# Side queries first, later casts, and rotation and gate products on GpSimd in a fused attention and expert kernel

**Profiler page.** How to read it: one execution, slowest core, us unless ns; L and a number is a source line. 1 busy time by engine, 2 the same in 40 slices (tenths; PEclk the granted TensorE clock), 3 DMA queues, 4 the chain that set the end, 5 groups by cost and what they waited for, 6 DMA issues and landing times.

```text
span 3567.4 us, 62415 instructions; the slowest of 8 cores (3536.6 to 3567.4 us)
## 1 busy us (share of the span) xinstructions
PE 2697.4 (76%) x14400; PEld 1283.8 (36%) x14400; DVE 1964.2 (55%) x2429; ACT 1777.8 (50%) x3679; POOL 237.6 (7%) x209
## 2 busy tenths in 40 slices
PE   4257677785887877888888778888887777778885
PEld 2134344332343433433334333434343323333332
DVE  4223156564666645667666556566554666766722
ACT  1023322463555545655555556665565555555564
POOL 1000000072000000000000000000000011001001
PEclk8689899997999999999999999999998889989987
DMA  8655422323222223132222222222222121111112
GB/s 146 126 123 137 123 74 93 84 69 55 53 51 53 65 54 89 32 66 53 48 42 69 55 74 38 58 61 57 50 51 50 61 73 66 48 64 52 34 55 79
DMA packets 102555, 243.61 MB, mean 68 GB/s; under 512 B 13764, under 2 KB 63844, under 8 KB 95460
## 3 DMA queue, kind: packets, MB, share of 16 engines
q0 software_dynamic: 18864, 84.42, 14.7%
q1 hardware_dynamic: 83380, 155.19, 13.3%
HBM read 275.73 MB, written 48.38 MB: 91 GB/s over the span
## 4 chain that ended last, share of the span: by engine, by line
PE 56%; DVE 18%; issue 12%; ACT 5%; DMA 5%; POOL 2%; SPq 1%; DVEq 1%; ACTq 0%; POOLq 0%
PE CTX L599 11%; PE AUX L456 11%; PE S L580 10%; DVE MX L644 10%; PE AUX L533 8%; PE AUX L538 4%; PE AUX L551 3%; PE AUX L546 3%; ACT P L912 2%; PE AUX L557 2%; DVE CXB L703 2%; DMA KP<-ST 1%; ACT EO L872 1%; DMA q_d<-ST 1%; POOL XN L1093 1%
## 5 line engine op out<-in xcount | busy, mean ns | idle before, releaser
L644 DVE TENSOR_REDUCE MX<-AUX 128x2 f32<-128x1024 f32 (+3 forms) x1200 | 1338.1, 1137 | 712.6 <-PE AUX L456 524.7
L912 ACT ACTIVATE P<-S 128x512 bf16<-128x512 f32 (+9 forms) x2560 | 1259.2, 534 | 693.7 <-PE S L580 373.5
L599 PE MATMUL CTX<-P,VP 128*128 128x512 bf16 (+9 forms) x2560 | 918.6, 361 | 337.9 <-ACT P L912 174.7
L456 PE MATMUL AUX<-KP,QP 128*128 128x512 bf16 (+3 forms) x2400 | 727.9, 378 | 368.2 <-DVE MX L644 137.4
L580 PE MATMUL S<-QP,KP 128*128 128x512 bf16 (+9 forms) x2560 | 916.8, 362 | 3.7 <-issue 0.6
L599 PEld LDWEIGHTS CTX<-P,VP 128*128 128x128 bf16 x2560 | 254.2, 99 | 697.4 <-issue 519.2
L456 PEld LDWEIGHTS AUX<-KP,QP 128*128 128x128 bf16 x2400 | 190.1, 99 | 751.2 <-issue 706.8
L580 PEld LDWEIGHTS S<-QP,KP 128*128 128x128 bf16 x2560 | 253.7, 99 | 286.2 <-issue 70.0
L533 PE MATMUL AUX<-XT,WK 128*128 128x512 bf16 x768 | 198.9, 408 | 41.3 <-DMA XT<-x0T 37.2
L872 ACT ACTIVATE EO<-AUX,BKQ 128x512 bf16<-128x512 f32 (+1 forms) x168 | 104.7, 674 | 237.2 <-PE AUX L533 231.9
L538 PE MATMUL AUX<-WV,XT 128*128 128x256 bf16 x1536 | 193.2, 281 | 15.8 <-DVE MX L644 7.0
(11 more groups left out here) (93 smaller groups left out, 1778.8 us busy)
## 6 DMA issues: line engine op xcount, KB each, us to landing
XT<-xbf_d SPq DMA_DIRECT2D x44, 1024.0 KB, 5.3
FW<-gu POOLq DMA_DIRECT2D x64, 512.0 KB, 5.2
TAB<-tab SPq DMA_DIRECT2D x48, 384.0 KB, 6.2
FW<-dn POOLq DMA_DIRECT2D x32, 512.0 KB, 5.2
XN<-x SPq DMA_DIRECT2D x32, 512.0 KB, 4.4
out<-XN SPq DMA_DIRECT2D x32, 512.0 KB, 2.9
KP<-ST SPq DMA_DIRECT2D x192, 64.0 KB, 2.0
QP<-q_d SPq DMA_DIRECT2D x32, 260.0 KB
```

Of the source, the lines that this page charges most:

```text
L456: i = e.matmul(aux[:, 512 * hh:512 * hh + cols], qp[:, qbuf(s), h, 128 * qt:128 * (qt + 1)], kp[:, n % NSLOT, h, 0:cols], start=True, stop ...
L599: e.matmul(CTX[:, c0:nq], vp[:, n % NSLOT, kt % 4, VO[h]:VO[h] + 128], P[t % 3][:, c0:nq], start=first, stop=last).then_inc(s_pv, 1)
L644: e.tensor_reduce(mx[:, m, 2 * p:2 * p + 2, qt, c], aux[:, :].rearrange("p (b n) -> p b n", b=2)[:, :, 0:cols], axis=AX.X, op=ALU.max).the ...
L912: e.activation(P[t % 3][:, c0:nq], S2[t % 3][:, c0:nq], AF.Exp, scale=0.125).then_inc(s_exp, 1)
```

**Timings so far.**

| what | us |
|---|---|
| time, median of 3 runs | 3629.66 |
| lowest and highest run | 3573.87, 3736.3 |
| profiled execution, its own time | 3568.95 |
| profiled execution, span of the slowest core (core 1) | 3567.4 |
| spans of the 8 cores | 3536.6 to 3567.4 |
| busy: TensorE (PE), VectorE (DVE), ScalarE (ACT), GpSimd (POOL) | 2697.4, 1964.2, 1777.8, 237.6 |

**Task.**

```python
# x: (8, 4096, 1024); layer 0
x = layernorm(x + attention(x, Wq, bq, Wk, bk, Wv, bv, Wo, bo))   # 16 heads of 64, causal
x = layernorm(x + moe(x, router_indices, routing_weights, gate_up, gate_up_bias, down, down_bias))

def rope_pair(q, k):                    # over the whole row of 1024, before the heads are split
    q_even, q_odd = q[..., ::2], q[..., 1::2]
    q_rot = concatenate([q_even * cos - q_odd * sin, q_even * sin - q_odd * cos])   # k likewise
...
scores = where(causal, -inf, Q @ K.T)
attn = softmax(scores / sqrt(64)) ; ctx = attn @ V ; return ctx @ Wo + bo
...
gate = minimum(gate_up[..., ::2], 7) ; up = clip(gate_up[..., 1::2], -7, 7)
inter = (up + 1) * gate * sigmoid(1.702 * gate)      # 8 experts, 2 per token
```

**Patch.**

- The side queries of a group are projected ahead of its first key chunk, not behind its last one, and their weights and inputs head GpSimd's queue. QP is loaded four slots later after its unit.
- The first row maxima are taken as soon as chunks 2 and 3 are projected.
- The casts of x into DRAM, Wo and bo are loaded later: the first casts wait for the store of key chunk 3, and the others are spread over the first side groups.
- Odd side groups take the chunks in the order 2, 3, 0, 1, so the first two chunks of a group are still in XT and aren't loaded again.
- All rotations but the first five, and the gate products of the experts, run on GpSimd, and EO has two buffers. The bound of `up` takes the +1 with it.
- The sums of the down-projection's bias, on GpSimd before and after, are spread over slots. The partial maxima (MX) are bfloat16, and TABQ lies in a part of HB.

```diff
--- before.py
+++ after.py
@@ -52,16 +52,14 @@
     def kchunk(self, s, c):
-        return 4 * s + c if s < 4 else 40 + c if s >= 28 else 16 + 8 * ((s - 4) // 8) + 7 - c
+        return 4 * s + (c + 2 * (s % 2)) % 4 if s < 4 else 40 + c if s >= 28 else 16 + 8 * ((s - 4) // 8) + 7 - c
...
         if n < 16:
-            out = [Unit("K", n)]
-            if n % 4 == 3:
-                out.append(Unit("Q2", n // 4))
+            out = ([Unit("Q2", n // 4)] if n % 4 == 0 else []) + [Unit("K", n)]
         else:
@@ -128,9 +126,12 @@
+        first = self.s1_side(0)
         for n in range(4):
             alone(self.proj(n))
-        alone(self.s1_side(0) + [Unit("M", 0, 0), Unit("M", 0, 1)])
+            if n >= 2:
+                alone([x for x in first if x.d == n - 2])
+        alone([x for x in first if x.d >= 2] + [Unit("M", 0, 0), Unit("M", 0, 1)])
         for s in range(4):
@@ -231,6 +232,16 @@
+def kept(n):
+
+    return 4 <= n < 16 and n % 4 < 2
+
+
+def xt_loads(n):
+
+    return sum(1 for m in range(4, n + 1) if m % 2 == n % 2 and not kept(m))
+
+
 def qchunk(s):
@@ -663,7 +674,7 @@
-    def dve_rope(e, x):
+    def rotate(e, x):
         r = x.rope
@@ -726,18 +737,18 @@
         e.tensor_scalar(U1, aux[:, 512:768], BGU[:, col + 8:col + 9], 7.0, ALU.add, ALU.min).then_inc(s_gu, 1)
-        e.wait_ge(s_gu, 3 * x.i + 2)
-        e.tensor_scalar(U1, U1, -7.0, None, ALU.max).then_inc(s_gu, 1)
-
-    def dve_glu_tail(e, x):
+
+    def pool_glu(e, x):
+        e.wait_ge(s_gu, 2 * x.i + 2)
+        e.tensor_scalar(U1, U1, -7.0, 1.0, ALU.max, ALU.add).then_inc(s_up, 1)
         e.wait_ge(s_sg, 2 * x.i + 2)
...
             e.wait_ge(s_u, od.find[("D", x.a - 1, 3, 0, 0)].u + 1)
-        e.scalar_tensor_tensor(INTT[:, 256 * x.b:256 * (x.b + 1)], U1, 1.0, GL,
-                               ALU.add, ALU.mult).then_inc(s_int, 1)
+        e.wait_ge(s_up, x.i + 1)
+        e.tensor_tensor(INTT[:, 256 * x.b:256 * (x.b + 1)], U1, GL, ALU.mult).then_inc(s_int, 1)
@@ -814,8 +825,6 @@
                 dve_copy(e, copy_at[k])
-            for x in tail_at.get(k, ()):
-                dve_glu_tail(e, x)
             for x in norm_at.get(k, ()):
@@ -832,7 +841,8 @@
             for x in rope_at.get(k, ()):
-                dve_rope(e, x)
+                if x.rope < 5:
+                    rotate(e, x)
             for x in scale_at.get(k, ()):
@@ -866,10 +876,10 @@
             e.wait_ge(s_u, x.u + 1)
-            if x.rope > 0:
-                e.wait_ge(s_rope, 3 * x.rope - 1)
+            if x.rope > 1:
+                e.wait_ge(s_rope, 3 * x.rope - 4)
             for half in range(2):
-                e.activation(EO[:, nq * half:nq * (half + 1)], aux[:, 512 * half:512 * half + nq], AF.Identity,
+                e.activation(EOS[x.rope % 2][:, nq * half:nq * (half + 1)], aux[:, 512 * half:512 * half + nq], AF.Identity,
                              bias=BKQ[:, col + half:col + half + 1]).then_inc(s_eo, 1)
@@ -1026,35 +1036,56 @@
...
     def pool_program(e):
...
+
         e.wait_ge(s_c, 16 * 12)
+        e.dma_start(WQ[0][:, :], io["wq"][0]).then_inc(s_wq[0], 16)
+        e.dma_start(XQ, io["xqT"]).then_inc(s_xq, 16)
         e.dma_start(WK[0][:, :], io["wk"][0]).then_inc(s_wk[0], 16)
...
         e.dma_start(XT[1][:, :], io["x0T"][1]).then_inc(s_xs[1], 16)
-        e.dma_start(WQ[0][:, :], io["wq"][0]).then_inc(s_wq[0], 16)
-        e.dma_start(XQ, io["xqT"]).then_inc(s_xq, 16)
         for n in range(2, 4):
...
         pool_weights(e, 1)
-        for i in range(4):
-            xcast(i)
-        e.dma_start(FW[:, :], io["wo"]).then_inc(s_wo, 16)
+
+        e.wait_ge(s_kp[3], 64)
+        xcast(0)
+        xcast(1)
         todo = {}
         for i in range(8):
-            todo.setdefault(24 * i + od.begin[0], []).append(("x", i))
+            todo.setdefault(18 * i + 56 + od.begin[0], []).append(("x", i))
+        for i in range(2, 4):
+            todo.setdefault(16 * i - 16 + od.begin[0], []).append(("x0", i))
+        todo.setdefault(48 + od.begin[0], []).append(("wo", 0))
         for wi in range(2, 8):
...
         side = od.find[("O", 3, 1, 0, 0)].slot
-        todo.setdefault(side + 6, []).append(("h1", 0))
+        for i in range(2 * NE):
+            todo.setdefault(side + 8 + 4 * i, []).append(("dnb", i))
         for pc in range(96):
@@ -1063,45 +1094,43 @@
             todo.setdefault(at, []).append(("piece", pc))
-        todo.setdefault(last_d.slot + 1, []).append(("wo", 0))
+        todo.setdefault(last_d.slot + 1, []).append(("wo", 1))
         for k in range(len(od.slots)):
+            for x in rope_at.get(k, ()):
+                if x.rope >= 5:
+                    rotate(e, x)
+            for x in tail_at.get(k, ()):
+                pool_glu(e, x)
             for what, x in todo.get(k, ()):
...
-                    e.wait_ge(s_pv, 24 * x + 1)
+                    e.wait_ge(s_pv, 18 * x + 57)
                     xcast(4 + x)
+                elif what == "x0":
+                    e.wait_ge(s_pv, 16 * x - 15)
+                    xcast(x)
                 elif what == "w":
...
                     pool_piece(e, x)
+                elif what == "dnb":
+                    pool_dnb(e, x // 2, x % 2)
                 elif what == "wo":
-                    e.wait_ge(s_u, last_d.u + 1)
+                    if x:
+                        e.wait_ge(s_u, last_d.u + 1)
+                    else:
+                        e.wait_ge(s_pv, 49)
                     e.dma_start(FW[:, :], io["wo"]).then_inc(s_wo, 16)
...
-        ci = n % 4 if n < 16 else 4 + (n - 16) % 8 if n < 40 else 11 - (n - 40)
+        ci = (n + 2 * (n // 4 % 2)) % 4 if n < 16 else 4 + (n - 16) % 8 if n < 40 else 11 - (n - 40)
         g = wi_of(n) % 4
-        pos = n % 4 if n < 16 else 7 - (n - 16) % 8 if n < 40 else n - 40
-        if n >= 4:
+        pos = ci if n < 16 else 7 - (n - 16) % 8 if n < 40 else n - 40
+        if n >= 4 and not kept(n):
             e.wait_ge(s_xc[ci], 16)
@@ -1164,11 +1193,10 @@
         e.wait_ge(s_c, 16 * 12)
+        e.dma_start(TABQ, io["tabq"][0]).then_inc(s_tabq, 16)
+        e.dma_start(q_d[:, :, 64, :].rearrange("s h c -> (s h) c"), io["zrow"]).then_inc(s_zr, 16)
         sp_x(e, 0)
-        e.dma_start(TABQ[:, :], io["tabq"][0]).then_inc(s_tabq, 16)
         e.dma_start(MASKS, io["masks"]).then_inc(s_mk, 16)
-        e.dma_start(BIASB[:, :], io["bo"][0].partition_broadcast(128)).then_inc(s_bo, 16)
-        e.dma_start(q_d[:, :, 64, :].rearrange("s h c -> (s h) c"), io["zrow"]).then_inc(s_zr, 16)
         todo = {}
@@ -1179,7 +1207,7 @@
             if x.kind == "Q2":
-                at(x.slot + LAG + 2, "q", x.a)
+                at(x.slot + LAG + 6, "q", x.a)
                 if x.a < 3:
```

More of the change, by code:

```diff
@@ L301, in build_program @@
     TAB = [sb(f"TAB{i}", [128, 1536], BF16) for i in range(2)]
-    TABQ = sb("TABQ", [128, 768], BF16)
     P = [sb(f"P{i}", [128, 512], BF16) for i in range(3)]
-    EO = sb("EO", [128, 1024], BF16)
+    EOS = [sb(f"EO{i}", [128, 1024], BF16) for i in range(2)]
     T = sb("T", [128, 1024], BF16)
@@ L320, in build_program @@
     IDENT = sb("IDENT", [128, 128], BF16)
-    MX = sb("MX", [128, 3 * 128], F32)
+    MX = sb("MX", [128, 3 * 128], BF16)
     MZ = sb("MZ", [128, 2 * 8 * 65], BF16)
@@ L335, in build_program @@
     H1 = HB[:, 2048:4096]
+    TABQ = HB[:, 3072:3840]
     BVB, INTT, CXS = HB[:, 2048:3072], HB[:, 2048:4096], HB[:, 2048:4096]
@@ L392, in build_program @@
     s_lse = sem("ln_sum")
-    s_lg = sem("ln_gate")
+    s_lg, s_up = sem("ln_gate"), sem("up_bounded")
     s_xb, s_dt, s_dm = sem("xbias"), sem("down_bias_part"), sem("down_bias")
@@ L420, in pe_bank @@
         elif y.kind == "G":
-            e.wait_ge(s_gu, 3 * y.i + 2)
+            e.wait_ge(s_gu, 2 * y.i + 2)
         elif y.kind == "D":
@@ L433, in pe_x @@
     def pe_x(e, n):
-        if n < 4:
-            e.wait_ge(s_xs[n], 16)
+        if n < 6:
+            e.wait_ge(s_xs[n if n < 4 else n - 2], 16)
         else:
-            e.wait_ge(s_xt[n % 2], 16 * (n // 2 - 1))
+            e.wait_ge(s_xt[n % 2], 16 * xt_loads(n))
     def s1_cols(x):
@@ L687, in dve_rope @@
             e.wait_ge(s_rope, 3 * r)
-        even, odd = (EO[:, nq * i:nq * (i + 1)].unsqueeze(1).to_broadcast([128, 2, nq]) for i in range(2))
+        even, odd = (EOS[r % 2][:, nq * i:nq * (i + 1)].unsqueeze(1).to_broadcast([128, 2, nq]) for i in range(2))
         st2, t2 = (a[:, 0:2 * nq].rearrange("p (a c) -> p a c", a=2) for a in (st, T))
@@ L964, in scalar_program @@
                 if part == 0:
-                    e.wait_ge(s_gu, 3 * x.i + 1)
+                    e.wait_ge(s_gu, 2 * x.i + 1)
                     if x.i > 0:
@@ L1005, in pool_weights @@
             e.wait_ge(s_u, last_unit_of_w(wi - 2).u + 1)
+        e.dma_start(WQ[wi % 2][:, :], io["wq"][g]).then_inc(s_wq[wi % 2], 16)
         e.dma_start(WK[wi % 2][:, :], io["wk"][g]).then_inc(s_wk[wi % 2], 16)
```

(19 more changed lines are left out.)

**Effect.** Change in run time: -3.7%.

The changed kernel takes 3438.08 us, median of 4 runs (3435.07 to 3455.01). The ratio to the kernel before is 0.9633 with a 95% interval of 0.958 to 0.9686, so it is faster by 3.7%. The ratio compares undisturbed executions alone; some executions of the kernel before had all cores of a die at a lower clock and lie higher, which is why its median, 3601.76 us over four runs, stands above its profiled 3568.95 us. The profiled execution after took 3437.69 us, with a span of 3436.1 us on the slowest core (core 4).

The account below looks back on a forecast made before the run. Transfers were taken to bound the opening, TensorE to set the pace from 700 us; 71 - 25 + 25 + 15 + 40 = 126 us less than 3569, about 3445, stated as 3455 us, 8 times in 10 between 3380 and 3560.

Parts of the forecast that it names:

- the opening: Start of the kernel: shorter waits for the key and side-query stores save 71 us, less 25 us given back.
- the boundaries of the side groups: Between side groups: an earlier query unit takes query store and load off the path, 25 us plus 15 us later.
- 71 us off: Opening: waits of 47.3 us for a key store and 23.9 us for the side queries' store shrink to a few microseconds.
- gave back 25 us: Opening: query weights and inputs ahead of the first keys, and casts under the side groups, cost an estimated 25 us.
- full to the third slice: Opening: the kernel is bound by its transfers, with the DMA engines full to the third slice; no separate size.
- forecast at 25 us: Boundary into the next side group: query store and load, 14.5 and 10.7 us, leave the path, saving 25 us.
- forecast at 15 us: Later side-group boundaries: the earlier query unit saves an estimated 15 us more.
- a GpSimd rotation fits: Rotations on GpSimd: 7.1 us each, 560 us in all, fit because keys and queries are made far ahead.
- counter-case: GpSimd passes delay SyncE's stores and loads: 200 us added, about 3645 us; slower by over 2% had chance 0.10.
- VectorE's relief in the main blocks: From 700 us on: moving 79 rotations to GpSimd saves 40 us, a sixth of TensorE's 259 us of waits.
- the gate products at nothing: Gate products on GpSimd: they get longer, with slack in most blocks; no term in the sum.
- named as relief: VectorE: moving rotations also removes its idle waits of 211 us for ScalarE ahead of them.

**Why the time came out near the prediction, and which steps were wrong.**

The change made the kernel 3.7% faster, 3438 us where 3455 was forecast, from a sum of 126 us less: 46 in the opening, 40 at the boundaries of the side groups and 40 in the main blocks. Between the two traces it is 129 us by medians over the cores. The main cause is in two places. The stretch from the start to the end of the first side group (group 0) got 55 us shorter, because the side queries come first and the casts, Wo and bo come later: TensorE's wait for the side queries ahead of the first maxima fell from 64.7 to 8.6 us. The main blocks 6 to 27 take 56 us less, because rotations and gate products left VectorE's queue. Another 16 us come from block 5. That the sum came out is partly luck: the 40 us of the boundaries did not come, and 41 us that were not forecast did, from the gate products (24.9) and block 5 (16.4).

These are TensorE's waits up to the end of group 0 (us in total, times, longest), before, to 273 us, and after, to 217 us:

```profile
PE AUX L456 <- DMA QP<-q_d: 87.2, 2, 64.7
PE AUX L533 <- DMA XT<-x0T: 37.2, 4, 29.7
```

```profile
PE AUX L544 <- DMA HB<-xqT: 26.0, 1, 26.0
PE AUX L467 <- DMA KP<-ST: 19.2, 1, 19.2
...
PE AUX L544 <- DMA XT<-x0T: 13.1, 2, 8.5
PE AUX L544 <- DMA XT<-xbf_d: 8.6, 1, 8.6
PE AUX L467 <- DMA QP<-q_d: 8.6, 1, 8.6
```

The two waits of 87.2 us are 64.7 us in the opening and 22.5 us at the boundary into group 1. The 19.2 us after the change are at that boundary.

**The opening: 46 us forecast (71 less 25 given back), 46 measured in these waits.** The mechanism held, and the sizes were wrong in two terms that cancel. The prediction took 71 us off by adding a key store and a query store of the chain of waits. TensorE's own wait there was 64.7 us and 8.6 are left, so 56 us were gained. It gave back 25 us for inputs and casts that move. The loads ahead of the first projections cost 1.9 us more (37.2 to 39.1), and the wait for a chunk that is read back from the later casts 8.6, so 10.5 us were given back. The prediction called the DMA engines full to the third slice; the page has 8, 6 and 5 tenths there, and full they were from 60 to 120 us, where the key store's 47.3 us lie (window, length, busy us by engine, PEclk, DMA share, GB/s). Before, after, and with the first four casts, Wo and bo issued early again:

```profile
60.00:120.00 60.00, 16.14 (x104) 10.44 (x102) 5.16 (x9) 5.90 (x14) 1.60 (x3) 0.64 1.01 144
```

```profile
60.00:120.00 60.00, 40.70 (x210) 20.38 (x212) 18.81 (x22) 11.43 (x31) 6.89 (x9) 0.80 0.76 118
```

```profile
60.00:120.00 60.00, 24.82 (x114) 11.88 (x114) 7.21 (x8) 5.16 (x12) 3.40 (x7) 0.67 1.02 142
```

Both halves of the change count in the stretch of 55 us: issuing the casts, Wo and bo early again made group 0 end 25.6 us later, and projecting the side queries last again made it end 23.0 us later, 9 of them at the boundary into group 1. The prediction did not separate the two. Their sum, 49 us, and the 9 us that rotations on GpSimd cost in this stretch leave about 15 us of the 64 to other parts or to their interplay. That rest was not tried.

**The boundaries of the side groups: 40 us forecast, about nothing measured.** This step failed. At the boundary into group 1, forecast at 25 us, the wait went from 22.5 to 19.2 us. At the later ones, forecast at 15 us, the waits went from 20.5 us to 29.6, and groups 1 to 3 from 315.9 to 317.4 us. Before, 273 to 590 us, and after, 218 to 539 us:

```profile
PE AUX L456 <- DMA QP<-q_d: 20.5, 2, 14.4
```

```profile
PE AUX L467 <- DMA KP<-ST: 16.8, 2, 12.9
PE AUX L467 <- DMA QP<-q_d: 12.8, 1, 12.8
```

The prediction took the query store and load off the path and did not ask what would end the wait then. The earlier queries do gain there: with the queries last again the wait into group 1 was 28.4 us and groups 1 to 3 took 16.0 us more, 25 us together and not 40. But the next thing a group's maxima wait for is the key store, and the same change put a slower rotation in front of it: on GpSimd three passes take 2.1 us each, 6.4 us in all, against 2.07 us on VectorE. With all rotations back on VectorE the key-store wait into group 1 fell from 19.2 to 11.2 us, the later ones from 16.8 to 1.3 us, and groups 1 to 3 took 18.7 us less. So even then the key store kept 11.2 us at the first boundary (7.5 to 14.2 over the 8 cores). The prediction had said that a GpSimd rotation fits because keys and queries are made far ahead. In the side groups they aren't: TensorE's first maxima of group 1 start at 199.32 us, 0.24 us after the key store has landed. The prediction's counter-case, stores held up behind slow rotations for 200 us in all, shows in the side groups, at 28.1 us.

**VectorE's relief in the main blocks: 40 us forecast for rotations, 56 measured in blocks 6 to 27, for two reasons.** Rotations on VectorE cost these blocks 34.5 us, so that term was mis-sized by little there; with block 5, where rotations on GpSimd cost 11.7 us, and the other main blocks about 27 of the 40 us are left. The prediction put the gate products at nothing (it counted only that they get longer), and they were worth 24.9 us: with them alone back on VectorE the kernel's ratio to the kernel before rose from 0.9633 to 0.9678. The mechanism, time on VectorE ahead of a maximum or a copy, fits most of it. TensorE's waits for maxima and copies in these blocks were 188 us before (93.1 and 95.2), 134 after (66.2 and 67.5), 159 with the rotations back (80.0 and 78.5) and 153 with the gate products back (82.1 and 70.5). Before, VectorE spent 86.9 us on rotations in these blocks (three passes of 42) and 62.1 us on the three gate operations, so each gave back 0.40 us of time for a microsecond taken out of its queue (34.5 / 86.9 and 24.9 / 62.1). The ratios are equal though VectorE also waited 67 us for ScalarE ahead of rotations there, which the prediction named as relief (211 us over the whole kernel; 200.4 of them for ScalarE); that suggests, without showing it, that this wait cost little. These are the lines of those operations in VectorE's groups of the kernel before, 960 to 2794 us (busy us, mean ns, idle before):

```profile
L694 DVE TENSOR_TENSOR ST<-ST,T 128x1024 bf16<-128x1024 bf16 x42 | 29.1, 692 | 4.4
L691 DVE TENSOR_TENSOR ST<-EO,TAB 128x1024 bf16<-128x1024 bf16 x42 | 29.0, 689 | 68.7 <-ACT EO L872 67.4 <-issue 0.9
...
L692 DVE TENSOR_TENSOR T<-EO,TAB 128x1024 bf16<-128x1024 bf16 x42 | 28.8, 685 | 0.0
...
L739 DVE SCALAR_TENSOR_TENSOR HB<-FT 128x256 bf16<-128x256 bf16 x58 | 24.7, 425 | 7.0 <-DVE FT L734 1.7
L734 DVE TENSOR_TENSOR FT<-SG,FT 128x256 bf16<-128x256 f32 x58 | 24.4, 421 | 19.3 <-ACT SG L974 18.5 <-issue 0.3
...
L730 DVE TENSOR_SCALAR FT<-FT 128x256 bf16<-128x256 bf16 x57 | 13.0, 227 | 6.1
```

**Moving all the rotations was worth nothing in sum.** With every rotation back on VectorE and the rest of the change kept, the ratio was 0.9633, the same as with them on GpSimd: 34.5 us lost in blocks 6 to 27, 28.1 us won in the side groups, and 11.7 us won in block 5, where GpSimd also carries the bias sums. With the side groups' rotations alone on VectorE the kernel took 3415.84 us, a ratio of 0.9554: the side groups ended 24.1 us earlier than after the change, and blocks 6 to 27 kept their gain.

**Block 5: not forecast, 16 us.** Before, GpSimd did all 16 sums of the down-projection's bias in a row and issued the first expert pieces behind them, and TensorE waited 27.8 us for the first one. The change spread the sums, and so the pieces went ahead of them. With the pieces alone put behind the sums again block 5 took 19.5 us more. Rotations and gate products on GpSimd cost the same block 11.7 and 7.5 us when each was undone alone; these three don't add up to 16.4, and how they meet in this block was not tried.

**What to carry to other kernels.**

When a wait is taken off a path, look for the wait that ends second, and ask whether the same change lengthens it: here the key store took the place of the query store. Price a move to a slower engine in each stage by itself, by the latency where its result is needed next and by the queue where it isn't; one move won 34.5 us in one stage and lost 28 in another. Where the DMA engines are full, as here from 60 to 120 us, both what is issued and the order in which results are needed count: later loads were worth 25.6 us, and earlier queries 23.0. And a sum that comes out is no proof of its terms: here two sizes cancelled in one stage, and gains that were not forecast stood in for 40 us that did not come.

**What the runs showed of the hardware.**

GpSimd took 2.12 to 2.13 us for a two-input pass over 128x1024 bfloat16, 10% less than its 2.36 us for float32 sums of that shape. The Trainium skill, "GPSIMD Engine Reference", section "Instruction dispatch", gives about 2.5 cycles an element for two inputs; at the 1.2 GHz of its section "Specifications" an estimate is 1024 x 2.5 / 1.2 = 2133 ns, and the trace agrees at this length. At 128x256 the same estimate is 533 ns, and the trace has 675 ns, so it does not carry over to short passes. An operation with one tensor input was no cheaper: the clamp of 128x256 took 1069 ns, and the product of two bfloat16 inputs of that shape 675 ns (GpSimd's groups after):

```profile
L743 POOL TENSOR_SCALAR FT<-FT 128x256 bf16<-128x256 bf16 x64 | 68.4, 1069 | 5.5 <-DVE FT L739 0.2
...
L751 POOL TENSOR_TENSOR HB<-FT 128x256 bf16<-128x256 bf16 x64 | 43.2, 675 | 13.8 <-POOL FT L745 13.3 <-PE AUX L474 0.5
```

Of the operations that stayed on VectorE, one kind alone got slower by more than 1%. The product that writes CT, whose two inputs lie in SBUF, went from 691 to 798 ns on average at 64x512 and from 418 to 1158 ns at 64x256, while the maxima, which read PSUM, stayed at 1223 and 1228 ns. In the trace after, the 108 of 128 products of 64x512 that ran beside no GpSimd pass took 684 ns on average and 690 at most, and all 15 that took over 750 ns ran beside one. Before, then after:

```profile
L718 DVE TENSOR_TENSOR CT<-CXB,REC 64x512 bf16<-64x512 f32 x128 | 88.5, 691 | 50.8 <-ACT REC L904 49.1
```

```profile
L729 DVE TENSOR_TENSOR CT<-CXB,REC 64x512 bf16<-64x512 f32 x128 | 102.2, 798 | 50.8 <-ACT REC L914 49.1
```

The Trainium skill, "SBUF — State Buffer", section "SBUF: two separate sides", says that a VectorE operation with two SBUF inputs and a GpSimd operation that reads SBUF lock each other out for a whole instruction. The trace agrees, and the price here was 25.5 us of VectorE's time on the slowest core, both shapes together (95.2 us before, 120.7 after).
